# Weights of mixed expert blocks: copied by ScalarE inside SBUF in place of DMA loads from DRAM

### Which function is being tuned?

```python
# x [16, 256, 256]: 4096 tokens of 256 values; E = 32 experts, I = 128, TOP_K = 4
x = layernorm(x + attention(x))                       # attention of a whole sequence
x = layernorm(x + cross_attention(x, ctx_1024))       # 16 heads, chunks of 64
topk_idx, topk_w = _route(tokens, router_weight, router_bias)
gate_vals = jax.nn.silu(jnp.einsum('th,eih->tei', tokens, gate_w))
up_vals = jnp.einsum('th,eih->tei', tokens, up_w)
hidden_vals = gate_vals * up_vals
expert_out = jnp.einsum('tei,ehi->teh', hidden_vals, down_w)
sel = jnp.take_along_axis(expert_out, topk_idx[:, :, None], axis=1)
mixed = (sel * topk_w[:, :, None].astype(sel.dtype)).sum(1)
sg = jax.nn.silu(jnp.einsum('bsh,ih->bsi', hidden_states, shared_gate_w))
su = jnp.einsum('bsh,ih->bsi', hidden_states, shared_up_w)
shared = jnp.einsum('bsi,hi->bsh', sg * su, shared_down_w)
x = layernorm(x + mixed + shared)
```

### Which lines change?

The 48 DMA loads (`load_wq`, four for each mixed block) go. In their place ScalarE copies the 768 columns of each quarter's expert from `w_flat` to `w_mix` (`act_wq`), one quarter in each of four consecutive blocks. The first mixed block's copies are placed in blocks 0 to 3; the next one's begin two blocks after a mixed block. Every second group loads eight offsets into ScalarE's registers, which SyncE did before. TensorE waits for ScalarE's semaphore `a_wq` in place of the DMA's `ld_wq`.

```diff
--- before.py
+++ after.py
@@ -33,7 +33,7 @@
 SEMAPHORES = (
     "a_gb", "a_hbT", "a_hg", "a_norm", "a_num", "a_pTb", "a_pr", "a_prT", "a_q", "a_row", "a_sc", "a_sha", "a_shb", "a_tanh",
     "a_v", "a_vo", "a_x1", "a_x1T", "a_x2", "a_x2T", "a_xbT", "a_z", "g_frs", "g_iota", "g_pow1", "g_pow2", "g_rs1",
-    "g_rs2", "g_add", "g_xc", "g_xc2", "ld_cT", "ld_const", "ld_hs", "ld_qk", "ld_vo", "ld_w", "st_hs0", "st_hs1", "ld_wq", "ld_we", "ld_x", "ld_xT",
+    "g_rs2", "g_add", "g_xc", "g_xc2", "ld_cT", "ld_const", "ld_hs", "ld_qk", "ld_vo", "ld_w", "st_hs0", "st_hs1", "ld_we", "ld_x", "ld_xT", "a_wq",
     "p_av1", "p_av2", "p_den", "p_down", "p_gu", "p_hbT", "p_k", "p_out2", "p_pTa", "p_pTb", "p_prT", "p_q", "p_rank",
     "p_router", "p_s1", "p_s2", "p_setup", "p_sg", "p_spread", "p_su", "p_sum", "p_tab", "p_vo", "p_x1T", "p_x2T",
     "p_xbT", "p_z", "st_zrow", "v_adr", "v_fve", "v_h1", "v_hb", "v_hb1", "v_hs", "v_key", "v_msel",
@@ -622,7 +622,7 @@
                     m = e.matmul(o[:, h * P:(h + 1) * P], wgu[s % WG][:, k * D + h * EI:k * D + (h + 1) * EI],
                                  xbT[s % 2][:, k * P:(k + 1) * P], start=k == 0, stop=k == DK - 1)
             if kind == "Q":
-                e.wait_ge(SEM["ld_wq"], 64 * (g + 1))
+                e.wait_ge(SEM["a_wq"], g + 1)
             for k in range(DK if kind == "Q" else 0):
                 for q in range(4):
                     at = k * P + q * QR
@@ -986,6 +986,15 @@
                 if n % UNROLL == 0:
                     w.update(values(mybir.EngineType.Activation, 1, n))
                 e.activation(wgu[s % WG][:, :], w_flat[:, bass.ds(w.pop(n), DK * D)], ACT.Copy)
+
+        def act_wq(e, g, q, w):
+            if q == 0 and g % 2 == 0:
+                w.update(values(mybir.EngineType.Activation, 1, FULL + 4 * g))
+            if q == 0 and g > 0:
+                e.wait_ge(SEM["p_down"], SLOTS.index(("Q", g - 1)) + 1)
+            m = e.activation(w_mix[:, q, :], w_flat[:, bass.ds(w.pop(FULL + 4 * g + q), 3 * D)], ACT.Copy)
+            if q == 3:
+                m.then_inc(SEM["a_wq"], 1)
 
         @blk.scalar
         def _(e):
@@ -1064,6 +1073,11 @@
                     act_hbT(e, s + 1)
                 if s + WG < BLOCKS:
                     act_wgu(e, s + WG, w)
+                for q in range(4):
+                    if s == q:
+                        act_wq(e, 0, q, w)
+                    if s > q + 1 and SLOTS[s - 2 - q][0] == "Q" and SLOTS[s - 2 - q][1] + 1 < GROUPS:
+                        act_wq(e, SLOTS[s - 2 - q][1] + 1, q, w)
             act_out(e)
 
 
@@ -1548,22 +1562,11 @@
             for u in range(2):
                 e.wait_ge(SEM[f"st_rowb{u}"], 16 * TOPK * nseq // 2)
 
-            def load_wq(g, q):
-                if q == 0 and g == 0:
-                    e.wait_ge(SEM["v_tab"], 1)
-                if q == 0 and g % 2 == 0:
-                    wanted.update(values(mybir.EngineType.SP, 1, FULL + 4 * g))
-                if q == 0 and g > 0:
-                    e.wait_ge(SEM["p_down"], SLOTS.index(("Q", g - 1)) + 1)
-                at = wanted.pop(FULL + 4 * g + q)
-                e.dma_start(w_mix[:, q, :], d["w_expert"].rearrange("p e n -> p (e n)")[:, bass.ds(at, 3 * D)])\
-                    .then_inc(SEM["ld_wq"], 16)
-
             def load_hs(i):
                 e.dma_start(hs_sb[:, i, :, :].rearrange("p k s -> p (k s)"), inner[:, i * DK * S:(i + 1) * DK * S])\
                     .then_inc(SEM["ld_hs"], 16)
 
-            at, wanted = {}, {}
+            at = {}
             for s, (kind, n) in enumerate(SLOTS):
                 if kind == "F" and n % UNROLL == 0:
                     at.update(values(mybir.EngineType.SP, 0, n))
@@ -1578,9 +1581,6 @@
                     for q, a in enumerate(quarter(n)):
                         e.dma_start(rowsb[s % ROWS][q * QR:(q + 1) * QR, :], routed[bass.ds(at.pop(a), QR), :])\
                             .then_inc(SEM[f"ld_row{s % ROWS}"], 16)
-                for q in range(4):
-                    if s > q and SLOTS[s - 1 - q][0] == "Q":
-                        load_wq(SLOTS[s - 1 - q][1], q)
                 if s == ROWS:
                     for u in range(2):
                         e.wait_ge(SEM[f"st_hs{u}"], 16 * nseq // 2)
```

### What does the profiler show before the change?

How to read it: one execution, slowest core, us unless ns; L and a number is a source line. 1 busy time by engine, 2 the same in 40 slices (tenths; PEclk the granted TensorE clock), 3 DMA queues, 4 the chain that set the end, 5 groups by cost and what they waited for, 6 DMA issues and landing times.

```text
span 818.2 us, 21719 instructions
## 1 busy us (share of the span) xinstructions
PE 739.3 (90%) x8250; PEld 625.6 (76%) x8250; DVE 563.5 (69%) x2038; ACT 472.0 (58%) x1110; POOL 369.3 (45%) x432
## 2 busy tenths in 40 slices
PE   9899999999999999999997772999999999999893
PEld 7778788888888888888876651887878787887661
DVE  4355678878887878788887574555555555556497
ACT  2666667667666766676664330566656565565034
POOL 0112212553455345434533564455555555555585
PEclk9999999999999999999998885999999999999998
DMA  6522223433343334343212324777877777772798
GB/s 250 166 98 63 77 73 91 142 120 118 110 138 124 119 98 137 124 125 99 79 67 92 108 97 132 245 256 254 252 258 259 255 259 265 250 228 105 311 422 320
DMA packets 69354, 138.83 MB, mean 170 GB/s; under 512 B 10881, under 2 KB 41089, under 8 KB 67202
## 3 DMA queue, kind: packets, MB, share of 16 engines
q1 hardware_dynamic: 56386, 102.17, 38.5%
q0 software_dynamic: 12864, 35.28, 11.4%
HBM read 89.53 MB, written 47.87 MB: 168 GB/s over the span
## 4 chain that ended last, share of the span: by engine, by line
PE 64%; DVE 12%; ACT 10%; issue 6%; another core or an unknown queue 5%; DMA 2%; POOL 1%; SPq 0%; POOLq 0%; ACTq 0%; DVEq 0%
PE banks L622 12%; PE banks L352 9%; PE banks L642 7%; PE banks L425 4%; PE banks L457 4%; PE banks L393 3%; PE banks L438 3%; PE banks L534 3%; PE banks L500 2%; PE banks L514 2%; PE banks L526 2%; PE banks L470 2%; PE banks L561 2%; DVE fst_tile L712 1%
## 5 line engine op out<-in xcount | busy, mean ns | idle before, releaser
L1472 POOL DMA_INDIRECT y<-yb_tile,idcol_tile x140 | 134.2, 958 | 123.3 <-DVE yb_tile L1311 90.6
L622 PE MATMUL banks<-spots_tile 128*128 128x128 f32 x1024 | 138.3, 279 | 4.6 <-ACT spots_tile L846 2.7
L1311 DVE SCALAR_TENSOR_TENSOR yb_tile<-banks,spots_tile 128x256 f32<-128x256 f32 x140 | 67.6, 483 | 96.2 <-PE banks L642 37.7
L622 PEld LDWEIGHTS banks<-spots_tile 128*128 128x128 f32 x1024 | 126.4, 194 | 7.1 <-ACT spots_tile L846 4.2
L1449 POOL DMA_INDIRECT routed<-row_tile,idx_tile x64 | 62.5, 977 | 72.3 <-PE banks L470 56.7
L988 ACT ACTIVATE spots_tile<-w_expert_tile 128x512 f32 x128 | 79.9, 624 | 26.3 <-DVE tab_i_tile L1286 20.1
L976 ACT ACTIVATE spots_tile<-banks 128x128 f32<-128x128 f32 x140 | 38.8, 277 | 79.4 <-PE banks L622 50.0
L642 PE MATMUL banks<-w_expert_tile,spots_tile 128*128 x256 | 78.6, 389 | 0.6 <-DVE spots_tile L1298 0.6
L1424 POOL TENSOR_TENSOR rs_tile<-ve_tile,half_neg_tile 128x2 f32<-128x2 f32 x16 | 11.1, 693 | 149.1 <-DVE ve_tile L1100 149.1
L1443 POOL DMA_INDIRECT routed<-row_tile,idx_tile x64 | 61.6, 963 | 36.5 <-issue 18.8
L352 PE MATMUL banks<-const_tile,spots_tile 128*128 128x128 f32 x292 | 59.2, 282 | 10.3 <-DVE spots_tile L1298 4.4
(11 more groups left out here) (259 smaller groups left out, 1842.5 us busy)
## 6 DMA issues: line engine op xcount, KB each, us to landing
w_early_tile<-w_expert SPq DMA_DIRECT2D x48, 384.0 KB
spots_tile<-routed SPq DMA_DIRECT2D x128, 129.0 KB
w_expert_tile<-w_expert SPq DMA_DIRECT2D x16, 768.0 KB
w_expert_tile<-y SPq DMA_DIRECT2D x12, 1024.0 KB, 17.0
cT_tile<-ctxT SPq DMA_DIRECT2D x16, 384.0 KB, 3.1
routed<-zrow_tile SPq DMA_DIRECT2D x16, 258.0 KB, 3.7
xT_tile<-xT SPq DMA_DIRECT2D x16, 256.0 KB
x_sb_tile<-x SPq DMA_DIRECT2D x16, 256.0 KB, 3.1
```

The costliest lines, as they stand in the source:

```text
L622: m = e.matmul(o[:, h * P:(h + 1) * P], wgu[s % WG][:, k * D + h * EI:k * D + (h + 1) * EI], xbT[s % 2][:, k * P:(k + 1) * P], start=k == ...
L1311: e.scalar_tensor_tensor(yb[s % YS][:, :], bank[6 + s % 2][:, 0:D], rowsb[s % ROWS][:, D:D + 1], rowsb[s % ROWS][:, 0:D], ALU.mult, ALU.ad ...
L1472: e.indirect_dma_start(y, bass.IndirectOffsetOnAxis(ap=idcol[n % ROWS][:, :], axis=0), yb[n % YS][:, :], None).then_inc(SEM[f"st_y{n % YS} ...
```

### What were the times without the change?

| | us |
|---|---|
| time, median of three runs | 784.99 |
| lowest and highest run | 782.59, 786.67 |
| span of the profiled execution | 818.2 |
| TensorE busy in it | 739.3 (90%) |
| VectorE busy | 563.5 (69%) |
| ScalarE busy | 472.0 (58%) |
| GpSimd busy | 369.3 (45%) |
| chain of waits that ended last: TensorE's share | 64% |

### What happened to the run time?

The edit cost 0.64% of the run time.

| | us |
|---|---|
| changed kernel, median of four runs | 790.14 (789.38 to 791.04) |
| kernel before, median of four runs | 784.33 (782.59 to 786.67) |
| ratio | 1.0064, 95% interval 1.0043 to 1.0085 |
| span of the changed kernel's profile | 788.7 |

The change costs about 5 us (the ratio) to 5.8 us (the medians): slower, clear of the noise, by less than 1%.

The account below looks back on a forecast made before the run. TensorE was taken to set the pace in the experts' stage (busy 38.14 of 40 us). Terms: 12 x 0.5 + 6 x 0.3 - 1 = 6.8, rounded down to about 6 us more, giving 791 us, range 783 to 799.

Parts of the forecast that it names:

- what the row of copies overruns: Experts' stage, four consecutive blocks: ScalarE 1.73 us against TensorE's 1.55; TensorE loses some 0.4 us a group, 0.5 to 0.6 with waits and address arithmetic.
- the new loads of addresses: ScalarE, every second group: loading eight addresses leaves it idle 0.40 us; counted in the sum as 6 x 0.3 us.
- what the DMA loads had cost: Experts' stage: the 48 loads of 384 KB lie beside the path; removing them may save about 1 us at the stage's start.
- The price of a copy: ScalarE, experts' stage: a 128x768 copy should cost 0.78 us, 37 us for all 48.
- The reserve: Between the transpose's copy-out and its matmuls, 0.93 us: the first copy takes 0.78, the next three overrun by 0.18 each.
- The other side: Experts' stage: rows and stores land sooner, long stretches shrink 0.7 us a group, copies hide; about 777 us; faster 0.12.

### Why was the prediction right, and where steps missed?

It forecast 791 us, slower; 790.14 was measured (784.33 before), 0.64% more (interval 0.43 to 0.85%). The place and the kind of the cost were right; three of the terms (what the row of copies overruns, the new loads of addresses, what the DMA loads had cost) were mis-sized, and they made up for one another in part.

**The main cause: in four consecutive blocks of each eleven ScalarE's work is longer than TensorE's.** TensorE needs 1.55 us a block; with a copy ScalarE needs 1.67 to 1.68 us, from copy-out to copy-out in the trace, and TensorE's distance became 1.64 to 1.69 us. With all loads kept and the copies added to a spare buffer the kernel took 0.92% more, 7.2 us (interval 0.65 to 1.19%). In the trace of the changed kernel these rows of four blocks account for 4.7 us, and what stands beside them for 2.5 us. The mean share doesn't tell this: ScalarE is busy 77.56 us in 100 after the change.

**The price of a copy.** The forecast took 0.78 us for 128x768, from what 256 columns more had cost; it holds ScalarE 0.73 to 0.75 us. The Trainium skill, page "ScalarE: Activation LUTs", section "What ACT_TABLE_LOAD costs", gives an activation with immediate scale and bias 186 ns and 0.833 ns a column, and lets neighbours overlap by about 93 ns. By that page an estimate is 826 ns for one copy and 733 ns from start to start. The trace agrees, with 0.83 to 0.89 us and 0.73 to 0.75 us.

**The reserve.** The forecast let the first copy vanish in the 0.93 us between the transpose's copy-out and the matmuls that need it, and counted 0.4 us for the next three. The trace has 0.14 + 0.15 + 0.10 = 0.39 us in a usual group: the size is right, the parts are not. ScalarE's work in a block with a copy is longer than TensorE's by 0.13 us and not by 0.18, and two of the copies come late enough to cost, not three: 0.14 and 0.15 us. The last 0.10 is a cost that the forecast didn't have: the gate and up matmuls of the last late block take 1.16 us in place of 1.06, and the block behind it starts that much later. So the 0.4 us came out partly by luck. Put into every second block, copies that met no load of addresses cost 0.06 us a group at most, so it is neither their sum nor contention.

**The loads of addresses.** The forecast priced the new ones, every second group, at 0.3 us each, 1.8 us in all. With the new ones made once only, the ratio was 1.0063 against 1.0064 of the change, so no cost of theirs could be measured; block by block the trace has 0.6 us for five of them. The new load stands behind a 512-column copy, and ScalarE starts its next copy only 0.08 us later than it would without (0.60 us in place of 0.52), not 0.40 us: about 0.1 us each, where the forecast had 0.3. And this step missed which loads cost: those for the full blocks do, old ones, once in eight, which hid in the reserve before. Where one falls among the copies, in five of the twelve groups, ScalarE's 512-column copy starts 0.36 to 0.64 us behind the tanh where 0.16 is usual, and TensorE loses 0.17 to 0.45 us, 1.7 us in all. In the run with the copies spread over every second block, where more of them met a load of addresses, eight of eleven groups lost 0.38 to 1.09 us, and the kernel still took 0.48% more than before (interval 0.29 to 0.67%). The times don't part that from the change's 0.64%; that the row of four is what costs is read from the traces, block by block. The size came out near by luck: what stands beside the 4.7 us of the copies' own overrun is about 2.5 us.

**What the loads had cost.** The forecast put them beside the path, and gave about 1 us for the stage's start. In the profile that it was made from, no mixed block waited for its weights. In the kernel before, profiled again, two of twelve did, 1.6 us in all, the first one and one two thirds through the stage. With 44 loads left out and no copies the kernel took 0.23% less, 1.8 us (interval 0 to 0.46%). So the term was nearer 1.8 us than 1, though the interval allows 1, and not all of it lies at the stage's start. How much of it is the loads' doing stays open: the wait at the first mixed block was gone in that run too, though its loads were kept.

**The other side**, rows and stores that land sooner and stretches after mixed blocks that shrink by 0.7 us a group, didn't come: those stretches are 1.95 us (2.1 to 2.2 in three groups) with the loads and without, and were long, 2.06 to 3.55 us, only in the first profile, whose span of 818.2 us was 34 us above the kernel's time.

The sum: 7.2 us for the copies and the addresses they expose, less 1.8 us for the loads, is 5.4 us; the forecast had 6 to 6.8, and the change measured 5.0 us by its ratio, 5.8 by its medians.

### What carries over to other kernels?

Work moved from a DMA queue to an engine that is "only two thirds busy" is priced block by block against the pace of the leading engine, together with the reserve between its result and the one who needs it; what else lived in that reserve, such as register loads once in eight blocks, comes out on the path when it is used up. Spreading the work helps only if the last piece is done before its reader, which may run two blocks ahead: with one copy in every second block, begun one block too late, TensorE waited 13.1 us; begun a block earlier, these waits were gone. And a profile whose span is far from the kernel's time is taken again before rates or waits are read from it.

### What did the runs show that was not expected?

- TensorE's busy share told nothing of the loss: 99.05 and 99.03 us of 100 before and after, with 810 and 785 matmuls. Eight matmuls of a block are drawn 1.06 us long when they run on, and 1.16 us when their operand comes late, and the first block behind a row of late ones comes 0.10 us later for it.
- DMA traffic of 280 GB/s at a DMA share of 0.86 held TensorE up by two waits of 1.6 us in all; full blocks took 1.55 us with it, and without a copy they took the same at 183 GB/s.
- Eight offsets read from SBUF into ScalarE's registers leave ScalarE idle for about 0.4 us (0.24 to 0.39 in the changed kernel), half the time of a copy of 128x768, where they stand between the tanh and the 512-column copy. Behind that copy they cost 0.08 us in all six cases of the changed kernel, but 0.51 us where a load had just been made in the same block, with the copies in every second block.
